# Expert cross attention as a four-slot pipeline, the values of a unit made directly behind the next unit's scores

### What is the reference?

```python
def _div_clamp_fp8(x, scale):
    y = jnp.clip(x.astype(jnp.float32) / scale, -FP8_MAX, FP8_MAX)
    y = y.astype(jnp.bfloat16).astype(jnp.float32)
    return _fp8_roundtrip(y)
...
ln_out = _ln(hidden_states, ln_w, ln_b)
q = _fp8_linear_pertensor(ln_out, wq, wq_scale, q_in_scale).reshape(b, s, g, hpg, d)
q = _ln(q, qln_w, qln_b)
k = _fp8_linear_pertensor(ln_out, wk, wk_scale, k_in_scale).reshape(b, s, g, d)
k = _ln(k, kln_w, kln_b)
v = _fp8_linear_pertensor(ln_out, wv, wv_scale, v_in_scale).reshape(b, s, g, d)
core = _gqa(q, k, v).reshape(b, s, nh * d)
qx = _fp8_linear_pertensor(ln_out, wqx, wqx_scale, qx_in_scale).reshape(b, s, g, hpg, d)
qx = _ln(qx, qxln_w, qxln_b)
kvx = jnp.einsum('bsi,oi->bso', cond, w_kv_x)
kx, vx = jnp.split(kvx, 2, axis=-1)
kx = _ln(kx.reshape(b, sc, g, d), kxln_w, kxln_b)
...
xout = _gqa(qx, kx, vx).reshape(b, s, nh * d)
cat = jnp.concatenate([core, xout], axis=-1)
catq = _div_clamp_fp8(cat, proj_smooth)
return jnp.einsum('bsi,oi->bso', catq, wproj) * (proj_in_scale * proj_w_scale)
```

### What was edited?

The loop of two lanes becomes a pipeline over the 64 units, one at a time, with one set of tiles and eight PSUM regions of their own. In turn i of the loop TensorE projects unit i, transposes the probabilities of unit i-2, makes the scores of unit i-1, the values of unit i-2 and the projection of unit i-3, and last transposes q and k of unit i. The weights of q and k are scaled and centred once, at the start and in the first six turns, so that a head has mean zero as it leaves TensorE; its variance is then the mean of its squares. The next block's rows are rounded one scaled copy at a time in turns 3 to 6 of each block. The second layer norm's scale and shift move into an activation that reads the transposed rows. The load of `ue` waits for the attention before, no longer for the end of the cross attention.

The removed lines are the loop bodies of the four engines (two lanes of eight units each). The core of what replaces them (the helpers left out wait for one semaphore, do what their name says on one unit and raise the next):

```diff
@@ GpSimd @@
+            def L2x_cat(i):
+                pool.wait_ge(L2x_omagic_done, i + 1)
+                if i > 0:
+                    pool.wait_ge(L2x_proj_done, i)
+                pool.tensor_tensor(cat[:, :, :], o16[:, :, :], omagic[:, :, :], ALU.add).then_inc(L2x_osum_done, 1)
+                pool.wait_ge(L2x_osum_done, i + 1)
+                pool.tensor_tensor(cat[:, :, :], cat[:, :, :], omagic[:, :, :], ALU.subtract).then_inc(L2x_cat_done, 1)
...
+            for i in range(67):
+                if i >= 3:
+                    L2x_cat(i - 3)
+                if 1 <= i < 65:
+                    L2x_prob(i - 1)
+                if i < 56 and i % 8 in (3, 4, 5, 6):
+                    L2x_quantise_sum(4 * (i // 8 + 1) + i % 8 - 3)
@@ ScalarE @@
+            def L2x_scale_weights(j):
+                act.wait_ge(L2x_const_done, 1)
...
+                for c in range(2):
+                    for h in range(4):
+                        w = wq[:, c, 512 * g + 128 * h:512 * g + 128 * h + 128]
+                        act.activation(w, w, ACT.Copy, scale=wfs[:, vq, c:c + 1], accum_out=wsum[:, j % 2, 4 * c + h:4 * c + h + 1])
+                    for h in range(2):
+                        w = wk[:, c, 256 * g + 128 * h:256 * g + 128 * h + 128]
+                        last = act.activation(w, w, ACT.Copy, scale=wfs[:, 2, c:c + 1] if part == 0 else 1.0, accum_out=wsum[:, j % 2, 8 + 2 * c + h:9 + 2 * c + h])
+                last.then_inc(L2x_scaled_done, 1)
...
+            def L2x_squares(i):
+                act.wait_ge(L2x_q_done, i + 1)
+                if i > 0:
+                    act.wait_ge(L2x_ss_done, i)
+                act.activation(sq[:, 0:4, :], L2x_q[:, :, :], ACT.Square)
+                act.wait_ge(L2x_k_done, i + 1)
+                act.activation(sq[:, 4:6, :], L2x_k[:, :, :], ACT.Square).then_inc(L2x_sq_done, 1)
...
+            def L2x_exp(i):
+                act.wait_ge(L2x_max_done, i + 1)
+                if i > 0:
+                    act.wait_ge(L2x_pT_done, i)
+                for h in range(4):
+                    last = act.activation(prob[:, h, :], L2x_s[:, h, :], ACT.Exp, bias=smax[:, h:h + 1], accum_out=esum[:, h:h + 1])
+                last.then_inc(L2x_exp_done, 1)
...
+            for i in range(66):
+                if i < 56 and i % 8 == 3:
+                    L2x_unT(i // 8 + 1)
+                if 1 <= i < 65:
+                    L2x_qkT(i - 1)
+                if i < 64:
+                    L2x_squares(i)
+                    L2x_vc(i)
+                    L2x_rstd(i)
+                if i >= 2:
+                    L2x_pTc(i - 2)
+                if 1 <= i < 65:
+                    L2x_exp(i - 1)
+                if i < 6:
+                    L2x_scale_weights(i + 2)
+                if i < 56 and i % 8 == 0:
+                    L2x_factor(i // 8 + 1)
@@ VectorE @@
+            def L2x_centre_weights(j):
...
+                dve.wait_ge(L2x_scaled_done, j + 1)
+                dve.tensor_scalar(wmean[:, j % 2, :], wsum[:, j % 2, :], -1.0 / 128.0, None, ALU.mult).then_inc(L2x_sums_done, 1)
+                dve.wait_ge(L2x_sums_done, j + 1)
+                for c in range(2):
+                    w = wq[:, c, 512 * g:512 * g + 512].rearrange('p (h d) -> p h d', h=4)
+                    dve.tensor_tensor(w, w, wmean[:, j % 2, 4 * c:4 * c + 4].unsqueeze(2).to_broadcast([128, 4, 128]), ALU.add)
+                    w = wk[:, c, 256 * g:256 * g + 256].rearrange('p (h d) -> p h d', h=2)
+                    last = dve.tensor_tensor(w, w, wmean[:, j % 2, 8 + 2 * c:10 + 2 * c].unsqueeze(2).to_broadcast([128, 2, 128]), ALU.add)
+                last.then_inc(L2x_centred_done, 1)
...
+            def L2x_ss(i):
+                dve.wait_ge(L2x_sq_done, i + 1)
+                dve.tensor_reduce(ssum[:, :], sq[:, :, :], AX.X, ALU.add).then_inc(L2x_ss_done, 1)
+
+            def L2x_norm(i):
+                dve.wait_ge(L2x_rstd_done, i + 1)
+                if i > 0:
+                    dve.wait_ge(L2x_kT_done, i)
+                dve.tensor_tensor(qk[:, 0:4, :], L2x_q[:, :, :], rstd[:, 0:4].unsqueeze(2).to_broadcast([128, 4, 128]), ALU.mult)
+                dve.tensor_tensor(qk[:, 4:6, :], L2x_k[:, :, :], rstd[:, 4:6].unsqueeze(2).to_broadcast([128, 2, 128]), ALU.mult).then_inc(L2x_norm_done, 1)
...
+            def L2x_max(i):
+                dve.wait_ge(L2x_score_done, i + 1)
+                dve.tensor_reduce(smax[:, :], L2x_s[:, :, :], AX.X, ALU.max, negate=True).then_inc(L2x_max_done, 1)
+
+            def L2x_recip(i):
+                dve.wait_ge(L2x_exp_done, i + 1)
+                if i > 0:
+                    dve.wait_ge(L2x_prob_done, i)
+                dve.reciprocal(erec[:, :], esum[:, :]).then_inc(L2x_recip_done, 1)
...
+            def L2x_smooth(i):
+                c = 4 * (i % 8)
+                dve.wait_ge(L2x_o_done, i + 1)
+                dve.tensor_tensor(ratio[:, :, :], L2x_o[:, :, :], smr[:, c:c + 4].unsqueeze(2).to_broadcast([128, 4, 128]), ALU.mult).then_inc(L2x_smooth_done, 1)
+                dve.wait_ge(L2x_smooth_done, i + 1)
+                if i > 0:
+                    dve.wait_ge(L2x_cat_done, i)
+                dve.tensor_scalar(o16[:, :, :], ratio[:, :, :], 448.0, -448.0, ALU.min, ALU.max).then_inc(L2x_oclip_done, 1)
+                dve.wait_ge(L2x_oclip_done, i + 1)
+                dve.tensor_scalar(oe16u[:, :, :], o16u[:, :, :], 0x7F80, None, ALU.bitwise_and).then_inc(L2x_oexpo_done, 1)
+                dve.wait_ge(L2x_oexpo_done, i + 1)
+                dve.tensor_scalar(omagic[:, :, :], oe16[:, :, :], 2.0 ** -6, 1.5 * 2.0 ** 20, ALU.max, ALU.mult).then_inc(L2x_omagic_done, 1)
...
+            for i in range(67):
+                if i >= 3:
+                    L2x_smooth(i - 3)
+                if i >= 11 and (i - 3) % 8 == 0:
+                    L2x_resid((i - 11) // 8)
+                if i < 64:
+                    L2x_ss(i)
+                    L2x_norm(i)
+                if 1 <= i < 65:
+                    L2x_max(i - 1)
+                    L2x_recip(i - 1)
+                if i < 6:
+                    L2x_centre_weights(i + 2)
+                if i < 56:
+                    n, s = i // 8 + 1, i % 8
+                    if s == 0:
+                        L2x_stats(n)
+                    if s == 1:
+                        L2x_u(n)
+                    if s in (3, 4, 5, 6):
+                        L2x_quantise(4 * n + s - 3)
+            L2x_resid(7)
@@ TensorE @@
+            def L2x_project(i):
+                n, part, g = i // 8, i // 4 % 2, i % 4
...
+                if i > 0:
+                    pe.wait_ge(L2x_norm_done, i)
+                for c in range(2):
+                    last = pe.matmul(L2x_q[:, :, :], xs[:, vq, c, :], wq[:, c, 512 * g:512 * g + 512], start=c == 0, stop=c == 1)
+                last.then_inc(L2x_q_done, 1)
...
+                if i > 0:
+                    pe.wait_ge(L2x_kTc_done, i)
...
+            L2x_uTr(0)
+            for i in range(67):
+                if i < 64:
+                    L2x_project(i)
+                if 2 <= i < 66:
+                    L2x_pTr(i - 2)
+                if 1 <= i < 65:
+                    L2x_scores(i - 1)
+                if 2 <= i < 66:
+                    L2x_pv(i - 2)
+                if i >= 3:
+                    L2x_proj(i - 3)
+                if i < 64:
+                    L2x_qkTr(i)
+                if i < 56 and i % 8 == 2:
+                    L2x_uTr(i // 8 + 1)
```

More of the change, by code:

```diff
@@ L397, in build_program @@
         inrc = view(sbuf, 42960, [4, 2])
-        lnb2 = view(sbuf, 42968, [2, 256])
+        lnb2 = view(sbuf, 42968, [2, 2])
+        wfs = view(sbuf, 42972, [4, 2])
+        nws = view(sbuf, 42980, [2, 2])
+        wsum = view(sbuf, 42984, [2, 12])
+        wmean = view(sbuf, 43008, [2, 12])
+        eps2 = view(sbuf, 43032, [1])
         nw2 = view(sbuf, 43480, [4, 2])
@@ L437, in build_program @@
[L437 to L448, removed]
@@ L460, in build_program @@
[L460 to L466, removed]
+        xs_p = [view(sbuf, 46152 + 1024 * p, [4, 2, 128]) for p in range(2)]
+        qk = view(sbuf, 48200, [6, 128])
+        sq = view(sbuf, 48968, [6, 128])
+        qT2 = view(sbuf, 49736, [4, 128])
+        kT2 = view(sbuf, 50248, [2, 128])
@@ new lines, in build_program @@
+        v2_r = [view(sbuf, 50504 + 256 * i, [2, 128]) for i in range(3)]
+        prob = view(sbuf, 51272, [4, 128])
+        pT2 = view(sbuf, 51784, [4, 128])
+        ratio = view(sbuf, 52296, [4, 128])
+        ssum = view(sbuf, 52808, [6])
+        rstd = view(sbuf, 52814, [6])
+        lnvar = view(sbuf, 52820, [6])
+        smax = view(sbuf, 52826, [4])
+        esum = view(sbuf, 52830, [4])
+        erec = view(sbuf, 52834, [4])
+        wps = view(sbuf, 52838, [1])
+        cat = view(sbuf, 45128, [4, 128])
@@ new lines, in build_program @@
+        omagic = view(sbuf, 45640, [4, 128])
+        o16 = view(sbuf, 44296, [4, 128], BF16)
```

(172 more changed lines are left out.)

1769 lines of the change are left out of this document (107 added, 1662 removed).

### What did one profiled run look like?

How to read it: one execution, slowest core, us unless ns; L and a number is a source line. 1 busy time by engine, 2 the same in 40 slices (tenths; PEclk the granted TensorE clock), 3 DMA queues, 4 the chain that set the end, 5 groups by cost and what they waited for, 6 DMA issues and landing times.

```text
span 2976.4 us, 40467 instructions
## 1 busy us (share of the span) xinstructions
PE 2328.8 (78%) x11860; PEld 1719.8 (58%) x11860; DVE 1960.5 (66%) x4630; ACT 1208.2 (41%) x2912; POOL 1031.1 (35%) x576
## 2 busy tenths in 40 slices
PE   5666657768789996887869878568877888878999
PEld 4222226644579864664646656466766666536777
DVE  4999992356554466776777777588988456553444
ACT  3323223224222253443424434356665444554444
POOL 1699991002000001233343333388888001010000
PEclk8887777759889987998989989789999877788998
DMA  2000000100200301000000000100000100000000
GB/s 99 0 0 0 0 0 0 43 12 14 85 15 0 147 26 45 1 1 1 0 1 0 0 1 0 42 1 1 1 2 19 62 0 0 0 0 1 0 0 14
DMA packets 13272, 47.21 MB, mean 16 GB/s; under 512 B 5759, under 2 KB 7529, under 8 KB 10617
## 3 DMA queue, kind: packets, MB, share of 16 engines
q1 hardware_dynamic: 13176, 46.14, 4.2%
HBM read 45.09 MB, written 1.05 MB: 16 GB/s over the span
## 4 chain that ended last, share of the span: by engine, by line
PE 43%; issue 18%; DVE 17%; POOL 15%; ACT 6%; DVEq 1%; DMA 0%; POOLq 0%; SPq 0%; ACTq 0%
POOL sbuf L885 5%; POOL sbuf L889 2%; POOL sbuf L1068 2%; POOL sbuf L1076 1%; DVE psum L3979 1%; PE psum L5932 1%; PE psum L5941 1%; DVE sbuf L4063 1%; PE psum L4491 1%; PE psum L4572 1%; DVE sbuf L3987 1%; ACT sbuf L1953 1%; PE psum L5922 1%; PE psum L6539 1%; PE psum L6598 0%
## 5 line engine op out<-in xcount | busy, mean ns | idle before, releaser
L1068 POOL TENSOR_TENSOR sbuf<-sbuf 128x1035 f32<-128x1035 f32 x128 | 248.5, 1971 | 0.9 <-ACT sbuf L1944 0.9
L5932 PE MATMUL psum<-sbuf 128*128 128x128 f32 (+1 forms) x1024 | 147.8, 295 | 72.6 <-ACT sbuf L1953 54.8
L1953 ACT ACTIVATE sbuf<-sbuf 128x1001 f32<-128x1001 f32 (+1 forms) x128 | 142.1, 1137 | 121.9 <-DVE sbuf L3987 78.8
L5932 PEld LDWEIGHTS psum<-sbuf 128*128 128x128 f32 (+1 forms) x1024 | 128.9, 155 | 94.1 <-ACT sbuf L1953 75.5
L4546 PE MATMUL psum<-sbuf 128*128 128x512 bf16 x192 | 75.0, 551 | 121.7 <-DVE sbuf L2450 121.7
L885 POOL TENSOR_TENSOR sbuf<-sbuf 128x1024 f32<-128x1024 f32 x32 | 138.7, 4335 | 33.6 <-DVE sbuf L2444 33.6
L2446 DVE TENSOR_TENSOR_SCAN sbuf<-sbuf 128x1024 f32<-128x1024 f32 x32 | 137.9, 4310 | 0.0
L889 POOL TENSOR_TENSOR sbuf<-sbuf 128x1024 f32<-128x1024 f32 x32 | 136.9, 4278 | 0.0
L3979 DVE SCALAR_TENSOR_TENSOR psum<-sbuf,psum 128x1024 f32<-128x1024 f32 (+1 forms) x96 | 122.3, 1274 | 14.9 <-PE psum L5922 8.3
L3987 DVE TENSOR_TENSOR sbuf<-psum,sbuf 128x1024 f32<-128x1024 f32 (+1 forms) x96 | 116.4, 1213 | 3.3
L4546 PEld LDWEIGHTS psum<-sbuf 128*128 x192 | 21.4, 122 | 165.2 <-issue 160.2
(11 more groups left out here) (2404 smaller groups left out, 6865.9 us busy)
## 6 DMA issues: line engine op xcount, KB each, us to landing
sbuf<-w_gu_d SPq DMA_DIRECT2D x1, 4096.0 KB, 12.4
sbuf<-w_p_d SPq DMA_DIRECT2D x1, 4096.0 KB, 25.3
sbuf<-w_qkv_d SPq DMA_DIRECT2D x3, 768.0 KB, 4.2
sbuf<-w_in_d SPq DMA_DIRECT2D x2, 1024.0 KB, 9.1
sbuf<-w_e_d SPq DMA_DIRECT2D x1, 2048.0 KB, 7.8
sbuf<-w_dn_d SPq DMA_DIRECT2D x1, 2048.0 KB, 16.6
sbuf<-w_q_d SPq DMA_DIRECT2D x1, 2048.0 KB, 7.7
sbuf<-w_qx_d SPq DMA_DIRECT2D x1, 2048.0 KB, 12.3
```

Source lines behind the costliest of these rows:

```text
L1068: pool.tensor_tensor(P_r[g % 7][:, :, :], rows.unsqueeze(2).to_broadcast([128, 23, 45]), cols.unsqueeze(1).to_broadcast([128, 23, 45]), AL ...
L1953: act.activation(Q_r[g % 6][:, 0:w], Q_r[g % 6][:, 0:w], ACT.Silu, scale=q8_p[n % 2][:, h:h + 1]).then_inc(L2f_silu_done, 1)
L5932: last = pe.matmul(Gps[0:m, c, :], Q_r[g % 6][:, 128 * c:128 * c + m], ident[:, :], start=h == 0 and c % 4 == 0, stop=h == 7, skip_group_c ...
```

### How fast was the old version?

| | before |
|---|---|
| time, median of 3 | 2979.18 us (2974.44 to 2980.44) |
| profiled execution, time and span | 2978.24 us, 2976.4 us |
| TensorE busy, mean granted clock | 2328.8 us (78%), 0.86 |
| VectorE busy | 1960.5 us (66%) |
| ScalarE busy | 1208.2 us (41%) |
| GpSimd busy | 1031.1 us (35%) |
| one pass of the cross attention's loop | 179.3 us |

### Did it help?

The edit saved 3.7% of the run time.

The changed kernel takes 2865.32 us (median of 4 runs, 2865.13 to 2869.89) against 2976.81 us beside it; the ratio is 0.9633 with a 95% interval of 0.961 to 0.9656. The profiled execution's span is 2863.5 us against 2976.4 us, 112.9 us less.

A forecast was written before the change was run, and what follows sets the result against it. VectorE's in-order chain was taken to bound each unit at 9.3 us: 64 x 9.3 = 595 us, plus start 20, drain 12 and weights 33, together 660 us against 741, 81 us less; 2898 us predicted, range 2855 to 2940.

The forecast's parts named there:

- The path: Cross attention: removes the slow end of each pass (last 30 us, TensorE busy 13.9 us), spreading the next block's quantising over units.
- TensorE's 8.8 us a unit: Cross attention: TensorE's work stays, 146.6/16 or 9.2 us a unit, estimated about 8.8 without the lower-clock stretches.
- The unit of 9.3 us: Cross attention: VectorE's in-order chain, 7 to 8 us and more where GpSimd overlaps, taken as 9.3 us; 64 units, 595 us.
- The work on the weights, 33 us: Centring of weights: in six units VectorE waits for activations (4.4 us) and adds four sums, 5.5 us each, 33 us.
- Start, drain and the end before: Cross attention: 20 us to start, 12 us to drain; before the change it ran from about 1167 to 1908 us, 741 us.
- The other side: Cross attention: VectorE and GpSimd overlap stretches the chain to 11.7 us a unit, stage 814 us, kernel 3052 us; slower 0.05.

### Why was the prediction right, and its size was off?

**The cause.** The cross attention fell from 748 to 634 us because TensorE is fed almost without a break: busy 94% at a granted clock of 1.00 in the middle, where a pass before had 82% at 0.93. In the new order, one unit to a turn of the loop, two parts made that together. With the next block's preparation put back at the block's end and VectorE's six statistics, aggregations and scalings of a unit put back, the kernel took 2973.8 us, level with the kernel before (ratio 0.9993, 0.9983 to 1.0003). Put back alone, the preparation cost 65.5 us and the statistics 74.2 us; both cost 108.5 us, less than the sum. Either one takes the 1.3 to 1.5 us that VectorE had to spare in a turn; only with the lighter work on a unit is there room for the rounding in the turns. What VectorE is late by reaches TensorE through ScalarE: its copy of the transposed probabilities stands in its program behind the root of the variances, which needs VectorE's sum, and TensorE waits for that copy (0.3 us in a turn that rounds nothing, 0.75 us in one that rounds a copy, up to 2.6 us with the statistics put back). No run moved that copy ahead of the root.

The order on TensorE counts as well: with the values of a unit made ahead of the next unit's scores the kernel took 2962.3 us, 97.0 us more. Scaling and centring the weights, which the lighter work needs, costs some 40 us (2822.3 us without it, 43.0 us less). The rest of the change gives about as much: with preparation and statistics put back and the work on the weights left out the kernel took 2931.3 us, 45 us below the kernel before, of which up to 17.9 us are a preparation of a fifth pass that the old loop did for nobody.

**The path.** The forecast took away the end of each pass and spread the rounding over the units. Right: with the preparation back at the end, TensorE stood 9.24 us in one wait, and q's projection behind it took 3.78 us at a clock of 0.50 instead of 1.88.

**TensorE's 8.8 us a unit.** The forecast took 9.2 us of TensorE's work and estimated 8.8 us without the stretches at the lower clock. Right in direction, and still too high: in the middle TensorE is busy 8.3 us a unit (94% of 8.82). With its wait a turn that rounds nothing takes 8.61 us, one that rounds a copy 9.04, and the mean of turns 8 to 62 is 8.82 us (485.3/55). That this mean equals the estimate is luck.

**The unit of 9.3 us: the term that was off.** The forecast set every unit by VectorE's chain of maximum, reciprocal, smoothing, sum and norm, with its waits for exponentials and root, beyond TensorE's 8.8 us. The order and the waits were as told. But the chain sets only the turns that round a copy, 24 of the 55 from turn 8 to 62: there VectorE waits for nothing but the exponentials and the root, and the turn takes 9.04 us, not 9.3. In the others it had 1.3 to 1.5 us to spare, in which it stood waiting for the squares, and the turn takes 8.61 us. 64 x (9.3 - 8.82) is 31 us, nearly all of the 33 us by which the time of 2865 us lies below the 2898 us forecast.

**The work on the weights, 33 us.** Right for the turns: turns 0 to 7 took 103.1 us against 70.6 for eight at the mean, 32.5 us more, and VectorE waited for the scaled weights 25.8 us in six, 4.3 us each where 4.4 was forecast. With that work left out the kernel took 43.0 us less: 33 us in these turns, 5.7 us at the start, and 4 us in the code behind the cross attention, which is the same in both kernels.

**Start, drain and the end before.** 20 us were forecast for the start, and it is 19.4 us from 1167 us to the first projection; 12 us for the drain, and it is about 18 us from the end of the last full turn (1783.5 us) to the last result. The forecast let the cross attention before end at 1908 us, but its next stage starts at 1915.4, so it took 748 us and not 741. The 6 us of the drain and these 7 us cancel, which is luck.

**The other side.** The forecast's strongest way to a slower kernel held that VectorE and GpSimd in each other's way would stretch the unit to 11.7 us. The overlap exists: the clip of a copy of 256 columns takes 1.02 us in a rounding turn, beside GpSimd's product of the probabilities, and 0.29 us where it stands alone. By an estimate from these it is what makes a rounding turn 0.43 us longer: the rounding takes VectorE 1.95 us against 1.49 us to spare, and with 0.7 us less it would have fitted; no run tried that. With the statistics put back the turns around a rounding did reach 10.9 and 12.6 us, but the clip took 1.02 us there too, so it was VectorE's longer chain and not a worse overlap.

### What carries over to other kernels?

Before moving a burst of side work into a steady loop, look in the loop for the engine that would do it and count what its waits leave over: this rounding needed VectorE's work on a unit cut first, and putting back either the burst or the heavier work cost 65 to 74 us of a gain of 110. Where one engine sets the pace, put work that is ready between a result and the step that needs it back from another engine: the next unit's scores between a transposition and the values that use it were worth 97 us. Look also at what stands ahead of such a copy on the other engine: here it was the root of the variances, and no run tried the copy ahead of it. A rewrite of weights at the start of a stage is paid at once and on the path, here some 40 us; it is worth asking whether an earlier stage leaves ScalarE and VectorE the time for it.

### What did the runs show of the hardware?

TensorE's granted clock fell behind some short waits too. With VectorE's statistics put back, a wait of 2.64 us, behind transpositions and scores, was followed by the values in 2.08 us instead of 1.13 and a granted clock of 0.59 over the next 3.5 us. Of 14 waits of 2.6 us in 400 us two were followed by values of 2.1 us, four by values of 1.2 to 1.7 us and eight by values of 1.13 us, so the length of the wait alone did not decide it. Behind a wait of 9.24 us, with the preparation put back at the block's end, q's projection took 3.78 us at a granted clock of 0.50, and 1.88 us at 1.00 in a turn without such a wait. The Trainium skill, "TensorE: Matmul & The Clock Gate", in the section "Part 1: The HAM clock gate", gives the two levels of 1.2 and 2.4 GHz; the 3.78 us and 1.88 us of q's projection at 0.50 and 1.00 agree with them.

VectorE's clip did not run slowly beside GpSimd, it ended with it. In one turn of the changed kernel GpSimd's product runs from 1474.58 to 1475.71 us and the clip, started at 1474.84, is done at 1475.86, 0.15 us later. The Trainium skill, "SBUF — State Buffer", in the section "SBUF: two separate sides", says that GpSimd and a VectorE instruction in a mode that uses two ports, or with two inputs from SBUF, lock a shared pair of ports for the whole instruction and that the other one waits; that agrees, with 1.02 us against 0.29, if the clip runs in such a mode, which the traces do not name.
